# Loads of graph 0 interleaved, a warm-up that needs no identity matrix, and new instruction orders on four engines

**Profiler page.** How to read it: one execution, slowest core, us unless ns; L and a number is a source line. 1 busy time by engine, 2 the same in 40 slices (tenths; PEclk the granted TensorE clock), 3 DMA queues, 4 the chain that set the end, 5 groups by cost and what they waited for, 6 DMA issues and landing times.

```text
span 113.0 us, 2404 instructions; the slowest of 8 cores (112.2 to 113.0 us)
## 1 busy us (share of the span) xinstructions
PE 107.6 (95%) x762; PEld 100.9 (89%) x762; DVE 90.8 (80%) x267; ACT 65.6 (58%) x140; POOL 58.8 (52%) x85
## 2 busy tenths in 40 slices
PE   4997999999999999999999999999999999999980
PEld 4996977889999898899999999889998899999980
DVE  0697899889999998979975858889974999396862
ACT  5077789799938214749347763989659934141000
POOL 3160498499999104995971297050000007988900
PEclk9999999999999999999999999999999999999999
DMA  2999899997796000000000000000000000002222
GB/s 65 238 266 276 257 347 364 290 174 234 239 315 232 21 0 0 0 6 3 0 0 0 0 6 0 0 0 6 0 0 0 0 0 9 0 0 93 93 93 93
DMA packets 5515, 10.50 MB, mean 93 GB/s; under 512 B 640, under 2 KB 1920, under 8 KB 5376
## 3 DMA queue, kind: packets, MB, share of 16 engines
q1 hardware_dynamic: 5360, 10.36, 29.9%
q10 hardware_dynamic: 144, 0.01, 0.1%
HBM read 9.31 MB, written 1.05 MB: 92 GB/s over the span
## 4 chain that ended last, share of the span: by engine, by line
PE 88%; DMA 7%; SPq 2%; DVE 1%; issue 0%
PE ps L724 81%; DMA wide<-in_adj 7%; PE ps L801 3%; PE ps L843 2%; SPq L247 1%; PE ps L756 1%; PE ps L878 1%; SPq L243 1%; DVE y L1382 0%; DVE inc L1203 0%; DVE xs L1387 0%; PE ps L923 0%; PE ps L932 0%
## 5 line engine op out<-in xcount | busy, mean ns | idle before, releaser
L724 PE MATMUL ps<-hy_hi,inc 128*128 128x258 f32 (+1 forms) x96 | 25.0, 289 | 0.6 <-DVE inc L1203 0.6
L724 PE MATMUL ps<-hy_lo,inc 128*128 128x256 f32 x96 | 24.6, 285 | 0.0
L724 PE MATMUL ps<-w_hi,r 128*128 128x256 f32 (+1 forms) x96 | 19.9, 321 | 0.0
L724 PEld LDWEIGHTS ps<-hy_hi,inc 128*128 128x128 f32 x96 | 17.7, 188 | 1.2 <-DVE inc L1203 0.8
L724 PEld LDWEIGHTS ps<-hy_lo,inc 128*128 128x128 f32 x96 | 17.8, 189 | 0.2
L724 PE MATMUL ps<-r,inct 128*128 128x256 f32 x96 | 17.3, 281 | 0.0
L724 PE MATMUL ps<-wk_hi,r 128*128 128x258 f32 (+1 forms) x64 | 16.7, 339 | 0.0
L384 POOL TENSOR_TENSOR r<-y,r 128x256 fp32r<-128x256 f32 x8 | 5.9, 758 | 19.3 <-ACT r L594 19.3
L724 PEld LDWEIGHTS ps<-w_hi,r 128*128 128x128 f32 x96 | 14.2, 189 | 1.3 <-ACT r L533 0.2
L724 PEld LDWEIGHTS ps<-r,inct 128*128 128x128 f32 x96 | 13.9, 188 | 0.1
L724 PEld LDWEIGHTS ps<-wk_hi,r 128*128 128x128 f32 x64 | 11.1, 189 | 1.2
(11 more groups left out here) (119 smaller groups left out, 252.9 us busy)
## 6 DMA issues: line engine op xcount, KB each, us to landing
wide<-in_adj SPq DMA_DIRECT2D x8, 256.0 KB, 9.3
adjt<-in_adj_t SPq DMA_DIRECT2D x4, 512.0 KB, 18.0
rest_row<-in_rest SPq DMA_DIRECT2D x1, 1152.5 KB, 18.2
xs<-in_x SPq DMA_DIRECT2D x4, 256.0 KB, 7.2
y<-in_w_t SPq DMA_DIRECT2D x2, 512.0 KB, 10.0
out_dram<-xs SPq DMA_DIRECT2D x8, 128.0 KB, 1.7
y<-in_wk SPq DMA_DIRECT2D x1, 768.0 KB, 19.8
w_n<-in_w SPq DMA_DIRECT2D x1, 512.0 KB, 10.7
```

The costliest lines, as they stand in the source:

```text
L724: return pe.matmul(dst, stationary, moving, start=first, stop=last, skip_group_check=True)
```

**Timings so far.**

| what | us |
|---|---|
| median of 3 runs | 115.49 (115.27 to 115.54) |
| profiled execution, its own time | 114.78 |
| its span, slowest core (7) | 113.0 |
| spans of the 8 cores | 112.2 to 113.0 |
| TensorE busy, matmuls | 107.6 (95%) |
| VectorE busy | 90.8 (80%) |
| ScalarE busy | 65.6 (58%) |
| GpSimd busy | 58.8 (52%) |

**Computes.**

```python
def hypergraph_conv(x, adj, W, b):
    H = (adj != 0).astype(x.dtype)
    w = adj.reshape(N, -1)[:, :C]                    # first row of adj
    xw = jnp.einsum('ncd,hd->nch', x, W)
    Dn = 1.0 / jnp.einsum('nce,ne->nc', H, w)        # 0 where not > 0
    Be = 1.0 / H.sum(axis=1)
    m = Be[:, :, None] * jnp.einsum('nce,nch->neh', H, xw)
    return Dn[:, :, None] * jnp.einsum('nce,neh->nch', H, m) + b
# block 1: h = relu(layernorm(x)); two hypergraph_conv with relu and layer_norm between them
x = x + _L0(h, adj, ...)
# block 2: attention weights times adj, normalised by rows; three hops, relu
for k in range(3):
    H = H + Xk @ Wk[k] + bk[k]
    Xk = jnp.einsum('bij,bjd->bid', transition, Xk)
x = x + relu(H)
```

**Change tried.** The six loads of graph 0 are issued as x first half, adj 0, adj 1, x second half, adj 2, adj 3, where both halves of x had come first. VectorE writes a tile of zeros (`blank`) as its first instruction, and the warm-up matmuls run on it and wait for it, not for the identity matrix; their number stays at 9. The lists of TensorE, VectorE, ScalarE and GpSimd are laid out anew for the whole kernel, with the same instructions in another order. No operation's size, buffer or engine changes. Beginning of the lists:

```diff
-            for h in range(2):
-                load_x(0, h)
-            for t in range(TI):
+            load_x(0, 0)
+            load_adj(0, 0)
+            load_adj(0, 1)
+            load_x(0, 1)
+            for t in range(2, TI):
                 load_adj(0, t)
...
@@ TensorE
+            pe.wait_ge(made_blank, 1)
+            for _ in range(WARM_MATMULS):
+                mm(ps[0][:, 3, 0:P], blank[:, :], blank[:, :], True, True)
             pe.wait_ge(made_ident, 2)
-            for _ in range(WARM_MATMULS):
-                mm(ps[0][:, 3, 0:P], ident[:, :], ident[:, :], True, True)
...
-            m_hi_mm(0, 0, 2)
-            m_hi_mm(0, 0, 0)
             m_hi_mm(0, 0, 1)
             m_lo_mm(0, 0, 1)
             flip(0)
+            m_hi_mm(0, 0, 0)
+            m_lo_mm(0, 0, 0)
+            m_hi_mm(0, 1, 1)
+            m_lo_mm(0, 1, 1)
+            m_hi_mm(0, 0, 3)
+            m_lo_mm(0, 0, 3)
             flip(1)
-            m_lo_mm(0, 0, 0)
+            flip(2)
             m_hi_mm(0, 1, 0)
+            m_hi_mm(0, 1, 3)
+            m_lo_mm(0, 1, 3)
+            flip(3)
+            m_hi_mm(0, 2, 3)
+            m_hi_mm(0, 0, 2)
...
@@ VectorE
+            dve.memset(blank[:, :], 0.0).then_inc(made_blank, 1)
 
             stats_of(0, 0, 0)
             stats_of(0, 0, 1)
             means_of(0, 0, 0, 2)
+            inc_of(0, 0)
             above_of(0)
             above_of(1)
+            h_lo_of(0)
+            h_lo_of(1)
+            inc_of(0, 1)
             stats_of(0, 0, 2)
             stats_of(0, 0, 3)
             means_of(0, 0, 2, 4)
+            inc_of(0, 2)
             above_of(2)
             above_of(3)
-            inc_of(0, 0)
-            h_lo_of(0)
-            h_lo_of(1)
-            inc_of(0, 1)
-            inc_of(0, 2)
+            inc_of(0, 3)
+            dn_terms_of(0, 2)
             h_lo_of(2)
             h_lo_of(3)
-            inc_of(0, 3)
-            dn_terms_of(0, 2)
             dn_terms_of(0, 3)
...
```

More of the change, by code:

```diff
@@ L392, in _ @@
             rs_of(0, 0, 2, 4)
-            for t in range(2):
-                w1_lo_of(t)
-                dn_product_of(t)
+            w1_lo_of(0)
+            w1_lo_of(1)
+            dn_product_of(0)
+            dn_product_of(1)
             v_of(0, 1, 0, 4)
             rs_of(0, 1, 0, 4)
[L398 to L404, removed]
+            for t in range(3):
+                h_lo_of(1, t)
+            for t in range(TI):
+                centre_w2(t)
             h_lo_of(1, 3)
@@ L407, in _ @@
                 w2_lo_of(t)
[L408 to L411, removed]
             v_r_of(0)
             rs_r_of(0)
-            xh_of(0, 3)
+            xh_of(0, 0)
+            skip_of(0, 0)
+            for t in range(1, TI):
+                xh_of(0, t)
+            g_lo_of(0, 0)
+            g_lo_of(0, 1)
             skip_of(0, 1)
             skip_of(0, 2)
-            g_lo_of(0, 0)
+            g_lo_of(0, 2)
+            g_lo_of(0, 3)
             skip_of(0, 3)
[L419 to L424, removed]
+            wk_lo_of(0)
+            xh_of(1, 0)
+            wk_lo_of(1)
             v_r_of(1)
             rs_r_of(1)
-            wk_lo_of(0)
-            wk_lo_of(1)
+            sum_bk(0)
+            for t in range(1, TI):
+                xh_of(1, t)
             v_of(1, 0, 0, 4)
             rs_of(1, 0, 0, 4)
[L431 to L434, removed]
+            g_lo_of(1, 0)
+            g_lo_of(1, 1)
+            skip_of(1, 0)
+            g_lo_of(1, 2)
+            g_lo_of(1, 3)
             sum_bk(1)
-            skip_of(1, 3)
+            for t in range(1, TI):
+                skip_of(1, t)
             v_of(1, 1, 0, 4)
@@ L439, in _ @@
             p_lo_of(0, 0)
[L440 to L444, removed]
+            p_lo_of(0, 1)
+            for t in range(TI):
+                y0_of(0, t)
+            p_lo_of(0, 2)
             for t in range(3):
+                y0_of(1, t)
+            p_lo_of(0, 3)
+            for t in range(TI):
                 p_lo_of(1, t)
[L447 to L450, removed]
+            y0_of(1, 3)
         @block.scalar
@@ L605, in _ @@
             act.wait_ge(made_ones, 4)
+            w_row_of()
             h_hi_first_of(0)
@@ L653, in _ @@
             for t in range(TI):
+                h_of(t)
+            for t in range(3):
                 m_hi_of(1, t)
-            h_of(3)
-            for t in range(TI):
[L657 to L670, removed]
+            for t in range(3):
+                y_hi_of(0, t)
+            m_hi_of(1, 3)
+            y_hi_of(0, 3)
+            u_hi_of(1, 0)
+            c0_of()
+            u_hi_of(1, 1)
+            g_hi_of(0, 0)
+            g_hi_of(0, 1)
+            wk_hi_of()
+            g_hi_of(0, 2)
+            relu_of(1, 0)
+            g_hi_of(0, 3)
+            relu_of(1, 1)
+            nt_hi_of(1, 0)
+            relu_of(1, 2)
+            nt_hi_of(1, 1)
+            relu_of(1, 3)
+            nt_hi_of(1, 2)
+            nt_hi_of(1, 3)
+            for t in range(TI):
                 y_hi_of(1, t)
@@ L674, in _ @@
             xt_hi_of(0, 0)
-            for t in range(3):
-                g_hi_of(1, t)
+            g_hi_of(1, 0)
+            g_hi_of(1, 1)
             xt_hi_of(0, 1)
+            g_hi_of(1, 2)
             g_hi_of(1, 3)
@@ L955, in _ @@
-            m_lo_mm(0, 1, 1)
+            m_hi_mm(0, 1, 2)
+            m_lo_mm(0, 1, 2)
             m_hi_mm(0, 2, 0)
             m_lo_mm(0, 2, 0)
+            m_hi_mm(0, 2, 2)
             m_hi_mm(0, 3, 0)
-            m_hi_mm(0, 1, 2)
-            m_hi_mm(0, 0, 3)
-            flip(2)
+            m_lo_mm(0, 3, 0)
             m_hi_mm(0, 2, 1)
[L963 to L966, removed]
+            for t in range(1, 3):
+                m_lo_mm(0, 2, t)
+                m_hi_mm(0, 3, t)
@@ L967, in _ @@
             m_lo_mm(0, 3, 1)
[L968 to L975, removed]
-            u_hi_mm(0, 1, 0)
[L977 to L983, removed]
+            m_lo_mm(0, 3, 2)
@@ L984, in _ @@
+            m_lo_mm(0, 2, 3)
+            m_hi_mm(0, 3, 3)
+            m_lo_mm(0, 3, 3)
+            u_hi_mm(0, 0, 0)
+            u_hi_mm(0, 1, 0)
+            for t in range(1, 3):
+                u_hi_mm(0, 1, t)
+                u_hi_mm(0, 0, t)
+            u_hi_mm(0, 0, 3)
+            for t in range(TI):
                 u_lo_mm(0, 0, t)
-            u_lo_mm(0, 0, 2)
-            u_lo_mm(0, 0, 3)
+            u_hi_mm(0, 1, 3)
             for t in range(TI):
                 u_lo_mm(0, 1, t)
+            z_hi_mm(0, 1, 0)
@@ L989, in _ @@
+            z_hi_mm(0, 0, 0)
+            z_hi_mm(0, 3, 0)
+            z_lo_mm(0, 1, 0)
             z_hi_mm(0, 2, 0)
[L990 to L994, removed]
+            z_lo_mm(0, 2, 0)
+            z_lo_mm(0, 0, 0)
+            z_lo_mm(0, 3, 0)
+            z_hi_mm(0, 1, 1)
+            z_hi_mm(0, 0, 1)
             mean_of_columns()
-            z_hi_mm(0, 1, 1)
-            z_lo_mm(0, 2, 0)
@@ L1024, in _ @@
-            m_lo_mm(1, 1, 0)
             m_hi_mm(1, 2, 1)
             m_lo_mm(1, 2, 1)
+            m_hi_mm(1, 1, 2)
+            m_lo_mm(1, 1, 2)
             m_hi_mm(1, 2, 2)
-            nt_mm(0, 2)
+            m_hi_mm(1, 1, 0)
+            m_lo_mm(1, 1, 0)
+            m_hi_mm(1, 2, 3)
+            m_hi_mm(1, 2, 0)
             m_lo_mm(1, 2, 2)
+            m_lo_mm(1, 2, 3)
+            for t in range(TI):
+                nt_mm(0, t)
             m_hi_mm(1, 3, 1)
-            for t in range(2, TI):
-                m_hi_mm(1, t, 0)
-                m_lo_mm(1, t, 0)
@@ L1034, in _ @@
-            m_lo_mm(1, 3, 1)
-            for t in range(2, TI):
-                m_hi_mm(1, 3, t)
+            m_hi_mm(1, 3, 2)
+            m_lo_mm(1, 2, 0)
+            m_hi_mm(1, 3, 0)
+            for t in range(3):
                 m_lo_mm(1, 3, t)
-            nt_mm(0, 3)
-            for t in range(TI):
+            m_hi_mm(1, 3, 3)
+            m_lo_mm(1, 3, 3)
+            for t in range(3):
                 y_mm(0, t)
+            y_w2_lo(0, 0)
+            y_mm(0, 3)
+            for t in range(1, TI):
@@ L1041, in _ @@
                 y_w2_lo(0, t)
[L1042 to L1045, removed]
+            u_hi_mm(1, 1, 0)
+            u_hi_mm(1, 1, 1)
+            u_hi_mm(1, 0, 0)
+            u_hi_mm(1, 1, 2)
+            u_hi_mm(1, 0, 1)
+            u_hi_mm(1, 1, 3)
+            u_lo_mm(1, 1, 0)
+            u_lo_mm(1, 1, 1)
+            g_mm(0, 1, 0)
+            g_mm(0, 1, 1)
+            g_mm(0, 0, 0)
+            g_mm(0, 0, 1)
@@ L1046, in _ @@
+            u_hi_mm(1, 0, 2)
+            u_hi_mm(1, 0, 3)
             for t in range(TI):
                 u_lo_mm(1, 0, t)
-            for t in range(TI):
-                u_lo_mm(1, 1, t)
-            for t in range(2):
[L1051 to L1065, removed]
+            g_mm(0, 3, 0)
+            g_mm(0, 1, 2)
+            g_mm(0, 0, 2)
+            g_mm(0, 2, 0)
+            g_mm(0, 0, 3)
+            g_mm(0, 2, 1)
```

(240 more changed lines are left out.)

233 lines of the change are left out of this document (104 added, 129 removed).

**Outcome.** The edit cost 1.0% of the run time.

The changed kernel takes 116.41 us (median of 6 runs) against 115.34 us of the kernel before in the same runs: a ratio of 1.010, interval 1.0072 to 1.0127. The ratios leave out slow runs, the medians do not: without its one slow run (127.52 us) the changed kernel's median is 116.28 us, and without one (118.91 us) that of the last kernel in the table of experiments is 117.25 us.

What follows compares the result with a forecast made beforehand. The prediction took TensorE to bound the kernel. From 115.49 us measured first, 0.55 us won by an earlier stage U and 0.1 us by finer mixing gave 114.85 us, with a range of 113.9 to 115.9 us.

Steps and rivals of the forecast that it cites:

- A gain must come from the start: Whole kernel: TensorE hardly waits from 11.00 us on, so time can be won only ahead of that.
- The warm-up begins 0.7 us earlier and the first products come near 6.8 us: Start of graph 0: warm-up about 0.7 us earlier than 1.62 us, first products near 6.8 us instead of 7.58 us.
- The last tile of adj is the last to arrive: Ahead of stage U: adj 3 lands unchanged, then flip and 21 products take 2.9 us; stage U at 13.9 us, 0.55 us won.
- the sentence on the other side: Later-stage waits for VectorE, or a late second half of x: 0.6 us beyond the gain, 116.1 us; chance of slower 0.18.
- The finer mixing of later stages wins 0.1 us: Later stages: the new order may close short gaps or open some, counted as 0.1 us won.

Runs made afterwards that it cites:

- the last kernel in the table of experiments: The changed kernel with graph 0's load order and VectorE's list up to stage U put back, TensorE and ScalarE as changed: 117.54 us, ratio 1.0234.

**Why the prediction was wrong.**

**The cause.** The changed kernel is 1.1 us slower (116.41 for 115.34 us) because the second half of x becomes the last thing that TensorE waits for ahead of stage U, graph 0's first products with the transposed incidence. This half goes through VectorE (statistics), GpSimd (a power, the inverse root of the variance) and ScalarE (the high part of the normed x) before TensorE can use it. In the median of the cores its statistics start at 8.41 us instead of 5.42 us, the power takes 1.82 us instead of 0.96, and the high part starts at 11.82 us instead of 8.22 us: 3.60 us later. After the change stage U starts 3.42 us behind this high part on every one of the eight cores; before, 5.86 us lay between them in the median, so 2.44 us were slack. What is left of the 3.60 us is 1.16 us, the delay of stage U (14.07 to 15.24 us). With the loads and the start of the lists put back and everything behind as changed, the kernel took 115.32 us, a ratio of 0.9997 to before (0.9966 to 1.0028): the loss is in the start.

**Which part of the start.** No part that was tried alone brings the time back. In the changed kernel four cores wait 0.19 to 0.97 us for the half's transfer; on the other four VectorE only comes to it later, behind the low parts of the first half, which wait for ScalarE. With the second half loaded third instead of fourth the kernel took 116.50 us: the half had landed by 6.6 us on core 0, but VectorE, whose list has other work ahead, came to it at 8.8 us. With its statistics also moved ahead in VectorE's list it took 117.45 us: stage U came at 14.59 us in the median, but in each of four executions the slowest core was one with a mean granted clock of 0.983 to 0.985 for TensorE, where most of the others had 1.000. With only the loads put back the kernel took 117.41 us, as VectorE then waits for adj 0 instead. With loads and VectorE's start put back, and the new lists kept on TensorE and ScalarE, it took 117.54 us: ScalarE's list held the half back to 10.50 us. The list of one engine alone, and those of ScalarE and VectorE together, were not put back, so the smallest part that would do is not shown.

**GpSimd's power.** It accounts for 0.6 us of stage U's delay: with VectorE's products of incidence and weights moved away from it, the power took 1.22 us and stage U came 0.60 us earlier on four of the five cores with the same statistics; on the fifth the load of W1 came last. The kernel took 116.11 us, a gain too small to tell from none. The Trainium skill, on the page "SBUF — State Buffer", section "Who interferes with whom", says that a VectorE instruction with two inputs in SBUF contends with a GpSimd instruction that reads SBUF, that the shared ports are an exclusive lock, and that the order of issue decides who blocks. One direction agrees: VectorE's product took 1.80 us instead of 0.69 us where GpSimd's low parts of W1 had started 0.04 us ahead of it. The other does not fit as simply. On core 0 of the changed kernel the power's row starts at 9.72 us and that of VectorE's product at 10.30 us, yet the power is the long one (1.82 us) and the product is not (0.69 us); and a second product of VectorE right behind the first left the power at 1.82 us. That the product lengthens the power is shown; how the two take turns is not.

Point by point:

- *A gain must come from the start.* The start decided the time, but by a loss.
- *The warm-up begins 0.7 us earlier and the first products come near 6.8 us.* The warm-up began at 1.04 instead of 1.62 us; the first products came at 7.29 us in the median (7.71 us before), as ScalarE now copies a row of weights ahead of the first high part. Stage U came later all the same.
- *The last tile of adj is the last to arrive, TensorE goes on at about 11.0 us and has a flip (four transposes of an incidence tile) and 21 products to do, so stage U starts at 13.9 us.* This is the step that failed. The last tile was no obstacle: VectorE took it up at 10.2 us in the median, without a wait on any core, and the flip was done before the 21 products. These took 2.74 us on the slowest core, where 21 x 0.118 = 2.5 us were counted, but they could not start at 11 us: they need the second half of x, whose high part started at 11.82 us in the median, and began at 12.2 to 13.6 us. The prediction followed only the transfer that had come last on the slowest core before (adj 3 ended the wait for stage U on two of the eight cores), and let the other operand's load move from second to fourth without working out when it would be ready. A late second half stood in the sentence on the other side, without a price of its own.
- *The finer mixing of later stages wins 0.1 us.* The stretch from stage U to the last product became 0.33 us longer in the profile (95.36 to 95.69 us in the median). On core 0 TensorE stands idle in it for 0.02 us or less in either kernel, so new waits are not the reason; what is longer is not shown, and neither is a cost in the time, as the run with the old start has the longer stretch too and took 115.32 us.

Together: the forecast put stage U 0.55 us earlier, at 13.9 us for 14.45 us on the slowest core. It came 1.88 us later there (16.33 us on the slowest core after) and 1.17 us later in the median of the cores. The median time missed the forecast by 1.56 us (116.41 for 114.85 us).

**What to carry to other kernels.**

When loads are reordered, follow every operand of the first gated product to its ready time, through each engine's list and on all cores, and not only the transfer that came last on one core before: here a half that had 2.4 us of slack was moved by 3.6 us. Parts of a start laid out over four engines can be worse than either whole: putting back the loads alone, or the loads and one engine's list, cost another 1.0 to 1.1 us. Look at two-input VectorE work beside a small GpSimd instruction on the path (0.6 us here), and at what the work meets where it is moved to.

**What was not expected of the hardware.**

- TensorE's granted clock can fall at the start again after the warm-up. On core 4 of the kernel with the half loaded third and its statistics moved ahead, TensorE was busy for 0.73, 0.35 and 0.25 us of the three microseconds from 6 to 9 us, and the clock then stood at 0.50, the lower of its two levels (1.2 GHz), from 9 to 12 us, while TensorE was fully busy. Less work did not always do this: on core 2 of the same execution TensorE was busy for 0.64, 0.20 and 0.00 us of the same three and for 0.54 us of the next, and the clock stayed at 1.00; what made the difference is not shown. Core 4 took 115.1 us where the seven others took 112.8 to 114.2 us. With only the loads put back, cores 0 and 2 stood at 0.50 from 10 to 12 us in the same way. In the kernel before and in the changed one the mean clocks of the profiled cores stay at 0.995 or above.
- A GpSimd power on two columns varied from 0.70 to 1.82 us with what VectorE ran beside it, and a VectorE product of 0.69 us took 1.80 us beside GpSimd.
